# Cross-partition sums and maximum of the weight quantization: from TensorE to GpSimd

## The diff under test

The sums of the second to fourth ternary weight and the maximum of the context are no longer made by TensorE (ones-matmul, two transposes) and VectorE. POOL's generator issues `partition_all_reduce` on the 128x1 column (three times, add) and on the 128x16 block (once, max), SBUF to SBUF. The constant of ones is gone. The context's scale is computed two steps earlier, since one hop between engines is left out; POOL's scaling of the context moves from its step 36 to its step 34.

```diff
--- before.py
+++ after.py
@@ -306,7 +306,7 @@
         self.lanes = a.new(4104)
         self.tmp, self.dst = a.new(2048, dt=BF16), a.new(2048, dt=BF16)
         self.f_tmp, self.f_sum, self.f_am, self.f_rc = a.new(512), a.new(512), a.new(16), a.new(16)
-        self.small, self.ones = a.new(12), a.new(128)
+        self.small = a.new(12)
         g.tern = {}
         for i, (name, _) in enumerate(self.TERNARY):
             g.tern[name] = (g.w(name)[:, 0:1024].bitcast(BF16), g.Z[:, 2 + 4 * i + 1:2 + 4 * i + 2])
@@ -337,37 +337,20 @@
         t.e.matmul(bank[:, 32:33], L[0:1, 32:160], L[0:1, 1:2]).then_inc(*sig.up("lane turned"))
         yield
         yield
-        for _ in range(3):
+        for _ in range(2 + 4 * 3):
             yield
-        for i in range(1, 4):
-            part, _, _ = self.z(i)
-            t.wait_ge(sig["ternary part"], i)
-            t.e.matmul(bank[:, 32 + i:33 + i], self.ones, part, start=True, stop=True).then_inc(*sig.up("ternary sum"))
-            for _ in range(4 if i < 3 else 3):
-                yield
         wd = L[:, 0:1024].rearrange("p (i n) -> p i n", i=4)
         for n in range(2):
             yield
             yield
             for a in range(2):
                 i = 2 * n + a
-                t.wait_ge(sig["ternary"], 4)
                 t.wait_ge(sig["int8 rows"], i + 1)
                 t.wait_ge(sig["int8 kept"], i)
                 t.wait_ge(sig["lane spread"], 1)
                 t.e.transpose(bank[:, 0:128], wd[:, i, 0:128], self.g.ident)
                 t.e.transpose(bank[:, 128:256], wd[:, i, 128:256], self.g.ident).then_inc(*sig.up("int8 turned"))
                 yield
-        for _ in range(2):
-            yield
-        t.wait_ge(sig["ctx part"], 1)
-        t.wait_ge(sig["int8 kept"], 4)
-        t.e.transpose(bank[0:16, 256:384], self.f_rc, self.g.ident).then_inc(*sig.up("ctx part turned"))
-        yield
-        yield
-        t.wait_ge(sig["ctx max"], 1)
-        t.e.transpose(bank[:, 384:400], self.f_tmp[0:16, 0:128], C[0:16, 0:16]).then_inc(*sig.up("ctx max turned"))
-        yield
 
     def act(self, a):
         sig = self.sig
@@ -403,7 +386,6 @@
                     v.wait_ge(v.own, v.n)
                     v.step(e.tensor_tensor(L[0:1, 1:1 + h], L[0:1, 1:1 + h], L[0:1, 1 + h:1 + 2 * h],
                                            ALU.add).then_inc(v.own, 1))
-                v.step(e.memset(self.ones, 1.0).then_inc(v.own, 1))
                 v.wait_ge(v.own, v.n)
                 e.memset(L[0:1, 32:160], 1.0).then_inc(*sig.up("lane total"))
                 v.wait_ge(sig["lane turned"], 2)
@@ -420,7 +402,7 @@
                 yield
                 v.wait_ge(sig["ternary sum"], i)
             v.wait_ge(sig["lane spread"], 1)
-            v.step(e.tensor_scalar(tot, self.bank[:, 32 + i:33 + i] if i else g.lane_total, 1.0 / 262144.0, eps, ALU.mult,
+            v.step(e.tensor_scalar(tot, tot if i else g.lane_total, 1.0 / 262144.0, eps, ALU.mult,
                                    ALU.max).then_inc(v.own, 1))
             v.wait_ge(v.own, v.n)
             v.step(e.tensor_scalar(half, tot, 0.5, None, ALU.mult).then_inc(v.own, 1))
@@ -449,14 +431,8 @@
         e.tensor_reduce(rc, cv, AX.X, ALU.max, apply_absolute_value=True).then_inc(*sig.up("ctx part"))
         yield
         yield
-        v.wait_ge(sig["ctx part turned"], 1)
-        v.step(e.tensor_reduce(self.small[0:16, 0:1], self.bank[0:16, 256:384], AX.X, ALU.max).then_inc(v.own, 1))
-        v.wait_ge(v.own, v.n)
-        e.tensor_copy(self.f_tmp[0:16, 0:128], self.small[0:16, 0:1].to_broadcast([16, 128])).then_inc(*sig.up("ctx max"))
-        yield
-        yield
-        v.wait_ge(sig["ctx max turned"], 1)
-        v.step(e.tensor_scalar(am, self.bank[:, 384:400], 1e-6, None, ALU.max).then_inc(v.own, 1))
+        v.wait_ge(sig["ctx max"], 1)
+        v.step(e.tensor_scalar(am, am, 1e-6, None, ALU.max).then_inc(v.own, 1))
         v.wait_ge(v.own, v.n)
         v.step(e.tensor_scalar(g.swc, am, 1.0 / 448.0, None, ALU.mult).then_inc(v.own, 1))
         v.step(e.reciprocal(rc, am).then_inc(v.own, 1))
@@ -471,9 +447,26 @@
 
     def pool(self, p):
         sig, L, e = self.sig, self.lanes, p.e
-        for _ in range(36):
+        for _ in range(8):
+            yield
+        for i in range(4):
+            part, tot, half = self.z(i)
+            if i:
+                yield
+                p.wait_ge(sig["ternary part"], i)
+                e.partition_all_reduce(tot, part, 128, bass.bass_isa.ReduceOp.add).then_inc(*sig.up("ternary sum"))
+                yield
+            yield
+            yield
+        for _ in range(8):
             yield
         cv, sv = (L[:, c:c + 2048].rearrange("p (g n) -> p g n", n=128) for c in (0, 2048))
+        yield
+        yield
+        p.wait_ge(sig["ctx part"], 1)
+        e.partition_all_reduce(self.f_am, self.f_rc, 128, bass.bass_isa.ReduceOp.max).then_inc(*sig.up("ctx max"))
+        yield
+        yield
         p.wait_ge(sig["ctx scale"], 1)
         e.tensor_tensor(sv, cv, self.f_rc.unsqueeze(2).to_broadcast([128, 16, 128]), ALU.mult).then_inc(*sig.up("ctx scaled"))
 
```

## The computation

```python
x = x + _L0_attn_ref(_layernorm(x), ...)          # 16 heads of 128, 4 kv groups, S = D = 256
x = x + _L0_xattn_ref(_layernorm(x), ctx_2048)    # context quantized to fp8 (blocks of 128)
x = x + _L0_ffn_ref(_layernorm(x), c_fc, c_proj)  # ternary weights
...
def ternary_quantize(w):                           # c_fc, c_proj, later w1, w2
    scale = jnp.maximum(jnp.mean(jnp.abs(w)), EPS)
    return scale * clamp(round(w / scale))
# fp8 block quantization: amax = max|w| of a block, q = (w * 448 / amax) as float8
```

## Where the time went without the edit

| | |
|---|---|
| median of 3 runs | 2508.8 us (2506.71 to 2510.56) |
| profiled execution, its time / its span | 2508.8 us / 2507.0 us |
| granted TensorE clock, mean | 0.897 |
| PE busy | 2085.1 us (83%) |
| DVE busy | 1624.7 us (65%) |
| ACT busy | 1077.6 us (43%) |
| POOL busy | 841.3 us (34%), 1356 instructions |
| POOL L729, the scaling of score blocks | 64 times, 1044 ns each |

### Profiler output for the unedited kernel

How to read it: one execution, slowest core, us unless ns; L and a number is a source line. 1 busy time by engine, 2 the same in 40 slices (tenths; PEclk the granted TensorE clock), 3 DMA queues, 4 the chain that set the end, 5 groups by cost and what they waited for, 6 DMA issues and landing times. The chain is left out here.

```text
span 2507.0 us, 37639 instructions
## 1 busy us (share of the span) xinstructions
PE 2085.1 (83%) x13190; PEld 1497.3 (60%) x13265; DVE 1624.7 (65%) x4163; ACT 1077.6 (43%) x2451; POOL 841.3 (34%) x1356
## 2 busy tenths in 40 slices
PE   6898966797797469995569899869999999997991
PEld 4787843464563235653136576548878888785671
DVE  4765657345465945554757898868788888876333
ACT  2256522232342323433665755335555555553230
POOL 3147523112011211111100000046666667764444
PEclk9999977898897569997579999979999999999996
DMA  6014200000000030000000000031111111106553
GB/s 247 26 62 143 83 17 1 1 2 1 1 1 27 0 146 1 1 2 36 1 1 1 1 1 1 23 119 39 43 39 51 43 39 39 49 29 223 107 140 103
DMA packets 51130, 118.33 MB, mean 47 GB/s; under 512 B 6112, under 2 KB 23008, under 8 KB 48832
## 3 DMA queue, kind: packets, MB, share of 16 engines
q1 hardware_dynamic: 46096, 103.21, 12.0%
q0 software_dynamic: 4560, 12.46, 2.3%
q10 hardware_dynamic: 288, 0.26, 0.0%
HBM read 94.02 MB, written 19.79 MB: 45 GB/s over the span
## 5 line engine op out<-in xcount | busy, mean ns | idle before, releaser
L2776 POOL TENSOR_TENSOR K<-K 128x512 f32<-128x512 f32 x128 | 134.7, 1052 | 152.8 <-DVE K L2573 152.8
L2183 DVE TENSOR_TENSOR_SCAN W<-W,ps 128x512 f32<-128x512 f32 x128 | 155.8, 1218 | 42.0 <-issue 24.5
L1269 ACT ACTIVATE K<-ps 128x768 f32<-128x768 f32 (+1 forms) x128 | 110.7, 865 | 165.6 <-PE ps L1085 163.7
L2135 PEld LDWEIGHTS ps<-K 128*128 128x128 f32 x1024 | 136.8, 196 | 65.8 <-issue 51.9
L2716 ACT ACTIVATE K<-ps,K 128x256 f32<-128x256 f32 x128 | 60.7, 475 | 251.1 <-DVE K L2557 251.1
L2568 DVE TENSOR_SCALAR K<-ps,K 128x128 f32<-128x128 f32 x384 | 130.8, 403 | 27.8 <-POOL K L2793 27.4
L2135 PE MATMUL ps<-K 128*128 128x128 f32 x1024 | 139.1, 280 | 8.1 <-DVE W L2183 8.1
L1307 POOL CAST K<-K 128x8 bf16<-128x8 f32 x64 | 14.7, 230 | 368.8 <-issue 210.1
L2154 PE MATMUL ps<-W,C 128*128 128x512 f32 x256 | 133.2, 603 | 0.7 <-DVE W L2191 0.6
L2469 PE MATMUL ps<-K 128*128 128x256 f32 x512 | 131.8, 380 | 0.7 <-ACT K L2735 0.7
L240 POOL TENSOR_SCALAR Z<-Z 128x1 f32<-128x1 f32 x80 | 19.3, 242 | 327.2 <-DVE Z L235 327.2
(11 more groups left out here) (523 smaller groups left out, 5782.4 us busy)
## 6 DMA issues: line engine op xcount, KB each, us to landing
W<-split_weights SPq DMA_DIRECT2D x32, 768.0 KB, 4.4
split_weights<-W SPq DMA_DIRECT2D x24, 384.0 KB, 2.5
W<-in_m SPq DMA_DIRECT2D x32, 256.0 KB, 5.0
results<-K SPq DMA_DIRECT2D x63, 128.0 KB
W<-in_wproj SPq DMA_DIRECT2D x1, 4096.0 KB, 12.9
W<-in_m SPq DMA_DIRECT2D x32, 128.0 KB, 5.2
W<-split_weights SPq DMA_DIRECT2D x1, 3072.0 KB, 20.0
W<-in_Wq SPq DMA_DIRECT2D x1, 2048.0 KB, 11.8
```

Source lines behind the costliest of these rows:

```text
L1269: e.activation(to, made, ACT.Exp, scale=self.SCALE).then_inc(*self.up("exp"))
L2135: m = e.matmul(ps[1 + 2 * (n % 2)][:, b * 128:(b + 1) * 128], self.dtuT[h][:, i, b * 128:(b + 1) * 128], self.diag[s % 4][:, b * 128:(b + ...
L2183: e.tensor_tensor_scan(self.st[i % 3], self.a[i % 3], ps[1 + 2 * (i % 2)][:, :], 0.0, ALU.mult, ALU.add).then_inc(*sig.up("m scan"))
L2776: e.tensor_tensor(Pv, Pv, st[:, 4:6].unsqueeze(2).to_broadcast([128, 2, 256]), ALU.mult).then_inc(*sig.up("x scaled"))
```

## Measured

Slower: a run takes 1.2% more time than it did.

The kernel after takes 2536.7 us (median of 4 runs, 2535.8 to 2540.7) against 2507.76 us before (median of 4, one more than in the table ahead of the prediction): a ratio of 1.0117 with a 95% interval of 1.010 to 1.0136, 28.9 us slower. The profiled execution took 2530.9 us, span 2529.1.

The account below looks back on a forecast made before the run. The prediction took POOL's in-order scalings in the first attention stage, closed 20 us per reduction, as the bound. Sums 33 plus maximum 15 minus 3 gain made 45 us, a few taken back by the pipeline: 2551 us, range 2524 to 2592.

Parts of the forecast that it names:

- The main cause: First attention stage: four reductions, each with code fetched before and back behind, close POOL 20 us; its scalings reach TensorE late.
- the context maximum: POOL's reduction behind its split work at 216.23 us: scaling ends at 237.3 against a reader at 222.60, 14.7 us late.
- a fetch and the reduction: Around each POOL reduction: 8.5 us per code fetch, one to two landings of a 5.7 us load, and 3 us reducing.
- 10.9 us that each sum was forecast to be late: Scaling behind each of three sums: ends at 127.3 us instead of before 116.41; three times make 33 us.
- the first closure: POOL at the first sum: closed 20 us from 106.25 us, next scaling ending at 127.3 against a read at 116.41.
- the gain of 3 us: Removed ones-matmuls, transposes and TensorE's 6.95 us block behind the context maximum: 3 us gained, as VectorE waits there for data.
- The rival that did not come: Routine resident, under 5 us, all four reductions hidden in slack: 2506 us; a time within 0.2% had chance 0.05.

## Review

### Why the prediction was right in direction and range, and too high in size

The prediction said 2551 us in a range of 2524 to 2592: POOL, which scales the score blocks of the first attention stage in program order, would be closed around each of the four reductions while code for them is fetched and then fetched back, and the scalings behind would come too late for TensorE. Measured were 2536.7 us, +28.9 us against the +42 to +45 forecast.

**The main cause holds.** In the kernel after POOL runs no tensor operation for 13.1, 13.3, 13.5 and 13.8 us around the four reductions, which take 0.4 us each. Of each closure around a sum the pipeline hides 7.5 to 9.7 us, as the loop falls back only 5.6, 4.3 and 3.8 us. TensorE's transposes, which read the scaled blocks, wait 2.8 us at the first sum and 7.2 us at the context maximum. With all sums and the maximum left on TensorE and VectorE and four reductions added on POOL whose results nobody reads, the kernel was 30.5 us slower than before, as much as with the change within the noise; its first stage grew by 26.3 us, with the change by 26.8. So the loss is POOL's closure, and not the new route of the sums or VectorE's wait for them (3.58 us at the first sum).

**The closure is paid per change of kind, not per reduction.** With each reduction issued twice in a row, the second starts at once, and the kernel took 2537.5 us, 31.9 us above before on its chip, against 28.9 with single ones. With a memset on either side of the reduction both memsets run at once, the 5.8 us lie between memset and reduction and the 7.1 us between memset and scaling. With the three sums in one reduction of a 128x3 block the delay up to the context part fell from 13.3 to 4.5 us (2531.5 us in all). That what is exchanged is code is an inference: the trace shows an engine that waits for nothing, and the gaps' dependence on the kind of the next instruction. The Trainium skill, GPSIMD Engine Reference, section 2.1, says that the first call of a freshly loaded routine pays about 6 us and that the profile shows no instruction for it. By that rule, the trace agrees in front of the reductions: 5.5 to 6.7 us in the seven traces that have them. Behind them the gap is longer, 6.7 to 7.6 us.

**Mis-sized: a fetch and the reduction.** The prediction put a fetch at 8.5 us, from the 5.7 us landing of a 1 MB load times one to two, and the reduction at 3 us: 20 us closed. Measured: 5.5 to 6.7 us before, 6.7 to 7.6 us behind, 0.4 us for the reduction: 13 to 14 us. The landing of a load was no measure for it. As everything beyond the slack counts in full, the 6 to 7 us too much in the closure account for the difference between the 10.9 us that each sum was forecast to be late and the 5.6, 4.3 and 3.8 us measured, 13.5 in sum against 33 forecast. At the first sum 5.3 of the 5.6 us are the wait of 2.83 us, 1.8 us for the 12 matmuls behind it at a lower clock, and 0.66 us of a wait for VectorE, which had stood for the sum.

**Misplaced, without effect.** The forecast let the first closure begin behind the scaling at 105.21 us of the kernel before. It begins one scaling later, behind the one at 109.67, and the block that it holds up is also read one step later. From the kernel before:

```profile
112.82 1.04 POOL L729 TENSOR_TENSOR K<-K 128x512 f32<-128x512 f32 x1 [2.11 <-DVE K L677]
...
121.17 0.60 PE L610 MATMUL ps<-C,K 128*128 128x128 f32 x4
```

From the end of the scaling ahead (110.71 us) the slack is 121.17 - 110.71 - 1.04 = 9.4 us, where the forecast had 116.41 - 106.25 - 1.04 = 9.1 us, about the same.

**Near by luck: the context maximum.** Its closure was forecast to cost 14.7 us. In the kernel after the loop's shift (how much later its scores start than in the kernel before) goes from 14.3 us ahead of it to 26.6 in the end: 12.3 us. But the measured closure of 13.8 us is 6.2 us shorter than the 20 of the forecast, so the forecast's own working would give 8.5 us with it. The rest are delays that it had not named. TensorE waits 7.21 us for the scaling behind the closure, and its next 12 matmuls take 1.7 us longer than in the loop. VectorE waits 7.02 us for a small layer-norm operation of POOL that was held up too; in the kernel before its waits for that operation are 0.9 us in sum. POOL, with two more operations of about 1.2 us per step here and the 3.6 us scaling of the context in the middle of it, works without a pause for 20 us to catch up. The shift is 23.7 us by then. It goes on to 29.4 us while VectorE rounds the context to fp8, where TensorE waits 2.74 us for VectorE, and falls back to 26.6; how the last 3 us come about is not shown.

**Wrong: the gain of 3 us.** It was to come mostly from TensorE, which no longer stands behind the context maximum. TensorE did issue the next scores early (7.3 us of the shift gone for that group), but then waited 7.56 us for VectorE, which still waits 9.39 us for the context's data. The eight matmuls behind it took 3.78 us, where they take 1.89 in the loop and took 2.84 at this place before:

```profile
211.79 2.84 PE L601 MATMUL ps<-K,W 128*128 128x256 f32 x8
```

The granted clock between 224 and 230 us is 0.50, the lower level of 1.2 GHz, against 0.69 in the 6 us from 210 us before. The shift went from 12.6 to 14.3 us: a loss of 1.7 us in place of the gain. The Trainium skill, TensorE: Matmul & The Clock Gate, Part 1, says that a gate halves TensorE's clock when the engine has been little busy; by that rule, the trace agrees, as TensorE was busy 0.46 us of the 8 before. The ones-matmuls that are gone gave 0.1 to 0.2 us each (the shift goes from -0.63 to -0.86 us at the first), as TensorE hardly waited for them.

**What the two errors make together.** With the measured closures in place of 20 us, the forecast's own working gives 3.9 + 4.2 + 4.4 us for the sums, 8.5 for the maximum and 3 of gain: 18 us, where the first stage grew by 26.8 and the kernel by 28.9. So a closure that was taken too long covered in part for the lower clock, the backlog and a gain that did not come. The direction and the main cause were understood; that the time lay within the range owes something to these errors of opposite sign.

**The rival that did not come.** A resident routine under 5 us, hidden in the slack, would have given 2506 us. The reduction is far under 5 us, and still the two gaps around it cost 13.

**What stays open.** The medians are 1 to 7 us further apart than the growth of the first stage (19.3 against 13.4 us with only the sums on POOL, 25.9 against 18.7 with the three sums in one reduction). The traces show lumps of 4 to 5.5 us in later stages of identical code at another granted clock: the state-space stage took 375.7 us at 0.92 in both of these, 371.6 at 0.95 before. They may not be chance: with the three sums in one reduction the mean granted clock of the four timed executions was 0.889 to 0.890, and in the seven of before beside them 0.893 to 0.900. Why the later stages get the lower clock more often is not known. Nor was it tried to move a reduction to a place where POOL has no scaling to do.

### What to carry to other kernels

Before an operation goes to an engine, ask what that engine does right before and right behind it, and whether both are of one kind: here a reduction of 0.4 us closed POOL for 13 us, and the loop hid 7 to 10 of that. If such an operation must be there, gather the work of several into one (three sums in one reduction: 4.5 us of delay in place of 13.3), or put it where the engine has nothing in a loop, which was not tried here. An engine at 33% of the span is not free when it has one link in every step of the loop.

### What the runs showed of the hardware

- POOL's `partition_all_reduce` took 0.40 us on a 128x1 column, 0.43 us on 128x3 and 0.39 us on 128x16 (float32, add or max).
- Between a tensor operation and such a reduction POOL stood 5.5 to 6.7 us (5.5 to 6.0 at the sums, 6.5 to 6.7 at the maximum), and between the reduction and the next tensor operation 6.7 to 7.6 us, in each of 22 cases in seven traces. A memset put into either gap ran at once, and so did a second reduction.
- Neither gap has an instruction of its own in the trace; they stand there as idle time with the releaser "issue". The table of busy times (POOL 841.3 and 840.4 us) doesn't show them at all.
